# Two edge convolutions of a graph network: edge harmonics applied on rows instead of on transposed columns

### What is the reference?

```python
# layer 3 (L2); layer 2 is alike, with a mean over the edges of a node, and an extra output column alpha
h0, h1 = x0 @ W_l1_0 * z / 8, einsum('nuc,uw->nwc', x1, W_l1_1) * z / sqrt(32)   # 64 scalars, 32 vectors
w  = silu(edge_features @ W_fc1 / sqrt(NEF)) @ W_fc2 / sqrt(RN)                   # 192 gates an edge
w0, w1, w2, w3 = split(w, [64, 128, 160])
e0, e1 = h0[edge_src], h1[edge_src]
y0, y1 = edge_attr[:, :1], edge_attr[:, 1:]                                       # 1 + 3 harmonics an edge
m0a = w0 * e0 * y0
m0b = w3 * einsum('eui,ei->eu', e1, y1) / sqrt(3)
m1a = (w1 * e0)[:, :, None] * y1[:, None, :]
m1b = w2[:, :, None] * (e1 * y0[:, :, None])
mid_s, mid_v = concatenate([m0a, m0b], 1), concatenate([m1a, m1b], 1)
ns, nv = segment_sum(mid_s, edge_dst), segment_sum(mid_v, edge_dst)
o0, o1 = _fctp_scalar_attr(ns, nv, z, W_l2_0, W_l2_1)                             # times z of the target
```

### Which lines change?

The harmonics and z are multiplied first, on rows (`EY`). ScalarE scales the source rows by the first of the four products (`scale`), VectorE forms the dot product with the other three (`dot`), and both write a row of 256 columns (`B`) that is transposed in two full halves. Block-diagonal weights of 128x128 take the place of the three component-wise matmuls and of the six selection matmuls; two products with the gates replace twelve and the two sums. The part of the output that has a direction is multiplied by the three harmonics on rows afterwards (`outer`). In the first pass normalisation moves from VectorE to ScalarE. Source rows are fetched three groups ahead instead of two, z two groups ahead. The longer removed parts can be read in the code above. Left out below are the set-up of buffers and counts, the host's packing of weights, and `turned_out`, `hidden`, `gates_out`, `statistics` and `factors`.

```diff
     "e0": {"w1": (P, 4 * S), "w2": (96, 8 * S), "w4": (96, 8 * 96),
...
-    "e1": {"fc1": (P, P), "fc2": (P, 192), "l1": (HALF, 2 * 3 * 96), "l2": (96, 4 * AW),
-           "gather": (P, 6 * 96)},
+    "e1": {"fc1": (P, P), "fc2": (P, 2 * P), "l1": (P, 2 * P), "l2": (P, 2 * (D + 1 + V))},
...
             def _(pool):
-                z_ahead = 2 if norm else 1
-                for g in (0, 1):
+                for g in range(2):
                     ga.index_of(pool, At.of(g))
-                    if g < z_ahead:
-                        gz.index_of(pool, At.of(g))
+                    gz.index_of(pool, At.of(g))
                     for t in range(T):
                         ga.fetch(pool, At.of(g), t)
-                        if g < z_ahead:
...
+                        gz.fetch(pool, At.of(g), t)
+
+                def rows_free(at):
+                    if norm:
+                        pool.wait_ge(relued.sem, relued.at(at))
+                    else:
+                        pool.wait_ge(scaled.sem, scaled.at(at))
+                        pool.wait_ge(vr_made.sem, vr_made.at(at))
+
+                rows_free(At.of(0))
+                ga.index_of(pool, At.of(2))
+                for t in range(T):
+                    ga.fetch(pool, At.of(2), t)
+
+                def body(at):
+                    more, z_more = at.within(-3, n), at.within(-2, n)
+                    if more:
+                        rows_free(at.next())
+                        ga.index_of(pool, at.back(-3))
                     if z_more:
-                        if not norm and at.has(1):
-                            pool.wait_ge(sc.u_ready.sem, sc.u_ready.at(at.back(1)))
-                        gz.index_of(pool, at.back(-z_ahead))
+                        pool.wait_ge(weighed.sem, weighed.at(at))
+                        gz.index_of(pool, at.back(-2))
                     if at.within(1, n):
                         sc.index_of(pool, at.back(1))
                     for t in range(T):
-                        if rows_more:
-                            ga.fetch(pool, at.back(-2), t)
+                        if more:
+                            ga.fetch(pool, at.back(-3), t)
                         if z_more:
-                            gz.fetch(pool, at.back(-z_ahead), t)
+                            gz.fetch(pool, at.back(-2), t)
                         if at.within(1, n):
                             sc.add(pool, at.back(1), t)
-                walk(pool, n, body, lag=1, ahead=2)
+                walk(pool, n, body, lag=1, ahead=3)
                 for g in (n - 1, n - 2):
                     pool.wait_ge(sc.added.of(At.of(g)), sc.added.at(At.of(g)))
 
...
+                def relu(at):
+                    act.wait_ge(means.sem, means.at(at))
+                    act.activation(sd[at.b][:, :], mv[at.b][:, :, 1], ACT.Sqrt, bias=eps[:, 0:1]).then_inc(std.sem, 1)
+                    act.wait_ge(inv.sem, inv.at(at))
+                    if at.has(2):
+                        act.wait_ge(scaled.sem, scaled.at(at.back(2)))
+                        act.wait_ge(vr_made.sem, vr_made.at(at.back(2)))
+                    for t in range(T):
+                        act.activation(HN[at.b][:, t, :], ga.rows[at.b][:, t, :], ACT.Relu, bias=nm[at.b][:, t:t + 1],
+                                       scale=rs[at.b][:, t:t + 1]).then_inc(relued.sem, 1)
+                def scale(at):
+                    wait_rows(act, at)
+                    act.wait_ge(weighed.sem, weighed.at(at))
+                    if at.has(2):
+                        act.wait_ge(turned.sem, turned.at(at.back(2)))
+                    act.activation(B[at.b][:, :, D:D + S], row[at.b][:, :, 0:S], ACT.Copy).then_inc(scaled.sem, 1)
+                    for t in range(T):
+                        y0 = EY[at.b][:, t, 0:1]
+                        act.activation(B[at.b][:, t, 0:S], row[at.b][:, t, 0:S], ACT.Copy, scale=y0
+                                       ).then_inc(scaled.sem, 1)
+                        act.activation(B[at.b][:, t, S:D].rearrange("p (i u) -> p i u", i=3),
+                                       row[at.b][:, t, S:D].rearrange("p (u i) -> p i u", i=3), ACT.Copy, scale=y0
+                                       ).then_inc(scaled.sem, 1)
...
                 def finish(at):
+                    if at.has(2):
+                        act.wait_ge(sc.merged.sem, sc.merged.at(at.back(2)))
                     for h in range(2):
                         act.wait_ge(mixed.sem, mixed.at(at, h + 1))
-                        if norm:
...
+                        act.activation(sc.U[at.b][:, 2 * h:2 * h + 2, 0:n_out],
+                                       FB[h][:, 0:2 * NF].rearrange("p (t c) -> p t c", t=2)[:, :, 0:n_out], ACT.Copy
+                                       ).then_inc(part_out.sem, 1)
+                for g in (0, 1):
+                    if norm:
+                        relu(At.of(g))
+                    scale(At.of(g))
+                    if g == 0:
+                        hidden(At.of(0))
+                        turned_out(At.of(0))
+                        gates_out(At.of(0))
+                def body(at):
+                    more = not at.last(n)
+                    if at.has(1):
+                        sc.act(act, at.back(1))
+                    if more:
+                        hidden(at.next())
+                        turned_out(at.next())
+                    if norm and at.within(-2, n):
+                        relu(at.back(-2))
+                    finish(at)
+                    if more:
+                        gates_out(at.next())
+                    if at.within(-2, n):
+                        scale(at.back(-2))
+                    if at.last(n):
+                        sc.act(act, at)
+                walk(act, n, body, ahead=2)
...
+                def weigh(at):
+                    dve.wait_ge(gz.here.of(at), gz.here.at(at))
+                    dve.wait_ge(ed_in.of(at), ed_in.at(at))
+                    if at.has(2):
+                        dve.wait_ge(scaled.sem, scaled.at(at.back(2)))
+                        dve.wait_ge(vr_made.sem, vr_made.at(at.back(2)))
+                        dve.wait_ge(outer_made.sem, outer_made.at(at.back(2)))
+                    dve.tensor_tensor(EY[at.b][:, :, :], ED[at.b][:, :, :], gz.rows[at.b][:, :, :].broadcast_to([P, T, 4]),
+                                      ALU.mult).then_inc(weighed.sem, 1)
...
-                def products(at, m):
...
+                def dot(at):
+                    wait_rows(dve, at)
+                    dve.wait_ge(weighed.sem, weighed.at(at))
+                    if at.has(1):
+                        dve.wait_ge(dotted.sem, dotted.at(at.back(1)))
+                    dve.tensor_tensor(VR[:, :, :].rearrange("p t (u i) -> p t u i", i=3),
+                                      row[at.b][:, :, S:D].rearrange("p t (u i) -> p t u i", i=3),
+                                      EY[at.b][:, :, 1:4].unsqueeze(2).broadcast_to([P, T, V, 3]), ALU.mult
+                                      ).then_inc(vr_made.sem, 1)
+                    dve.wait_ge(vr_made.sem, vr_made.at(at))
+                    if at.has(2):
+                        dve.wait_ge(turned.sem, turned.at(at.back(2)))
+                    dve.tensor_reduce(B[at.b][:, :, D + S:2 * P], VR[:, :, :].rearrange("p t (u i) -> p t u i", i=3),
+                                      AX.X, ALU.add).then_inc(dotted.sem, 1)
+                def products(at):
                     dve.wait_ge(gate_out.sem, gate_out.at(at))
                     if at.has(2):
                         dve.wait_ge(mixed.sem, mixed.at(at.back(2)))
-                    products(at, 0)
...
+                    for h in range(2):
+                        dve.wait_ge(filled.sem, filled.at(at, h + 1))
+                        dve.tensor_tensor(GG[at.b][:, h, :], LB[h][:, :], WW[at.b][:, h, :], ALU.mult
+                                          ).then_inc(made.sem, 1)
+                def outer(at):
+                    for h in range(2):
+                        dve.wait_ge(part_out.sem, part_out.at(at, h + 1))
+                        if at.has(1):
+                            dve.wait_ge(sc.u_ready.sem, sc.u_ready.at(at.back(1), h + 1))
+                        a = FB[h][:, 0:2 * NF].rearrange("p (t c) -> p t c", t=2)[:, :, n_out:NF]
+                        dve.tensor_tensor(TMP[:, 2 * h:2 * h + 2, :].rearrange("p t (u i) -> p t u i", i=3),
+                                          a.unsqueeze(3).broadcast_to([P, 2, V, 3]),
+                                          EY[at.b][:, 2 * h:2 * h + 2, 1:4].unsqueeze(2).broadcast_to([P, 2, V, 3]),
+                                          ALU.mult).then_inc(outer_made.sem, 1)
+                    for h in range(2):
+                        dve.wait_ge(outer_made.sem, outer_made.at(at, h + 1))
+                        u = sc.U[at.b][:, 2 * h:2 * h + 2, S:D]
```

(232 more changed lines are left out.)

127 lines of the change are left out of this document (23 added, 104 removed).

### What did one profiled run look like?

One profiled execution on the slowest core, in us unless ns is written; L12 is line 12 of the kernel. 1 busy time (PEld: TensorE's weight loads), 2 busy tenths in 40 slices (PEclk: granted clock), 3 DMA queues, 4 the chain that ended last, 5 costly groups with the idle time before them and its releaser, 6 DMA issues. The chain is left out here.

```text
span 8437.3 us, 133981 instructions
## 1 busy us (share of the span) xinstructions
PE 7599.4 (90%) x36856; PEld 4087.5 (48%) x36856; DVE 6837.9 (81%) x11773; ACT 2832.3 (34%) x6378; POOL 5450.8 (65%) x3973
## 2 busy tenths in 40 slices
PE   8799999978999789888888797999999999999998
PEld 7744444435555588865555693333333333333332
DVE  6677777767777699964454587999999999999998
ACT  6622222223333477742222482222222222222221
POOL 0034334347777434357777206999999999999997
PEclk9999999988888788889999898999999999999999
DMA  8812222222222344432222486777777777777775
GB/s 316 320 35 39 37 38 38 37 36 48 47 48 48 84 160 159 162 97 47 47 46 47 155 299 222 261 262 248 256 254 252 258 256 254 256 248 258 252 258 194
DMA packets 639737, 1345.55 MB, mean 159 GB/s; under 512 B 123100, under 2 KB 239772, under 8 KB 639272
## 3 DMA queue, kind: packets, MB, share of 16 engines
q1 hardware_dynamic: 437736, 1068.26, 36.2%
q0 software_dynamic: 180320, 177.17, 12.4%
q10 hardware_dynamic: 21600, 99.17, 3.3%
HBM read 1038.53 MB, written 305.67 MB: 159 GB/s over the span
## 5 line engine op out<-in xcount | busy, mean ns | idle before, releaser
L1441 POOL TENSOR_TENSOR e_rs<-e_rs,e_a 128x1024 f32<-128x1024 f32 x784 | 2001.0, 2683 | 43.3 <-DMA e_rs<-e_spill_s 25.4
L1649 DVE TENSOR_TENSOR e_rv<-e_rv,e_a 128x1536 f32<-128x1536 f32 x392 | 1517.4, 3871 | 21.1 <-DMA e_rv<-e_spill_v 21.1
L568 POOL DMA_INDIRECT table_X<-e_so,e_si x392 | 643.5, 1642 | 818.9 <-ACT e_so L545 549.8
L1730 PE MATMUL e_acc<-e_rv,e_w 128*64 128x512 f32 x2352 | 814.1, 626 | 181.4 <-DVE e_rv L1649 181.4
L1730 PE MATMUL e_acc<-e_rs,e_w 128*64 128x512 f32 x3136 | 926.1, 602 | 4.9 <-POOL e_rs L1441 4.9
L1062 DVE TENSOR_TENSOR e_pq<-e_ww,e_gb 96x512 f32<-96x512 f32 x588 | 376.4, 679 | 572.0 <-PE e_gb L1141 570.6
L831 PE MATMUL e_acc<-e_f,e_w 96*96 96x512 f32 (+3 forms) x2548 | 798.2, 607 | 0.0
L1739 PE MATMUL e_acc<-e_ft,e_w 128*32 128x512 f32 x4704 | 752.3, 599 | 0.4 <-DVE e_ft L1643 0.4
L1643 DVE TENSOR_TENSOR e_ft<-e_tb,e_a 128x1536 f32<-128x1536 f32 x392 | 683.8, 1744 | 6.6 <-PE e_tb L1715 6.4
L1643 DVE TENSOR_TENSOR e_ft<-e_tb,e_xv 128x1536 f32<-128x1536 f32 x392 | 682.5, 1741 | 0.0
L1133 PE MATMUL e_eb<-e_xt,e_w 80*96 80x512 f32 (+1 forms) x1176 | 604.0, 638 | 19.9 <-DVE e_sv L1067 19.9
(11 more groups left out here) (191 smaller groups left out, 15884.4 us busy)
## 6 DMA issues: line engine op xcount, KB each, us to landing
e_rs<-e_spill_s SPq DMA_DIRECT2D x784, 512.0 KB, 5.7
e_rv<-e_spill_v SPq DMA_DIRECT2D x1568, 192.0 KB
table_H<-n_h ACTq DMA_DIRECT2D x98, 640.0 KB, 3.0
e_xv<-e_spill_v SPq DMA_DIRECT2D x196, 192.0 KB, 4.6
table_AGG<-n_zero ACTq DMA_DIRECT2D x49, 648.0 KB
n_a<-table_AGG SPq DMA_DIRECT2D x98, 324.0 KB, 3.8
n_x<-in_X SPq DMA_DIRECT2D x49, 640.0 KB, 7.7
table_X<-n_y SPq DMA_DIRECT2D x49, 640.0 KB, 4.7
```

What stands on the lines that cost most here:

```text
L568: pool.indirect_dma_start(self.core.d[self.table], bass.IndirectOffsetOnAxis(ap=self.index[at.b][:, t:t + 1], axis=0), self.out[at.b][:, t ...
L1441: pool.tensor_tensor(o, o, A0[at.b][:, :].unsqueeze(1).broadcast_to([P, 2, GR]), ALU.mult).then_inc(ss_made.sem, 1)
L1649: dve.tensor_tensor(RV[c % 4][:, :, :], RV[c % 4][:, :, :], A1[at.b][:, :, :], ALU.mult).then_inc(vv_made.sem, 1)
L1730: ins = pe.matmul(AS[S * half:S * (half + 1), :], lhs, rhs, start=j < 2, stop=True, skip_group_check=True)
```

### How long did it take before?

| | value |
|---|---|
| time, median of 3 runs | 8440.26 us (8433.23 to 8443.75) |
| profiled execution, its own time | 8439.02 us |
| span of its profile | 8437.3 us |
| busy over the span | PE 90%, DVE 81%, POOL 65%, ACT 34% |
| first edge convolution (L1 of the network), 1900 to 2400 us | PE 452, DVE 383, ACT 190, POOL 373 us busy of 500; granted clock 0.88 |
| second one, 3860 to 4600 us | PE 627, DVE 365, ACT 202, POOL 558 us busy of 740; granted clock 0.92 |
| waits of POOL for ACT and for a DMA, first one, 2100 us to its end (37 groups) | 9.4 + 33.8 us |
| VectorE, compare and placing of a group, first one | compare 0.69; early 0.68, rank 0.69, own 0.22, off 0.22 and 0.16, own 0.16, target 0.17 us |

### What did the forecast say?

GpSimd, issuing twelve indirect transfers per 512 edges, was taken to bound both edge passes. 8440 + 163 (second-pass wait) + 91 (first-pass wait) - 30 (old waits) - 10 (weight loading) = 8654 us, range 8560 to 8740.

### What happened to the run time?

The kernel now needs 2.0% more time.

The changed kernel takes 8602.9 us (8590.95 to 8603.98, 4 runs) against 8436.74 us for the kernel before on the same chip (8414.79 to 8443.75, 4 runs): ratio 1.0198, 95% interval 1.0177 to 1.0219. It is slower, by 166 us.

The account below looks back on a forecast made before the run.

Parts of the forecast that it names:

- That GpSimd bounds both passes, and that relief of TensorE and VectorE frees little: Both edge passes: GpSimd's twelve indirect transfers per 512 edges stay; removed TensorE and VectorE work lies behind them, freeing little.
- The way of the wait: Both passes: late z delays VectorE's product, then ScalarE's scaling (second) or VectorE's placing (first), which GpSimd's next turn needs.
- The term that was too large: Second pass: GpSimd's index copy moves from 4229.27 to 4232.7, costing 3.4 us a group, 163 us over 48 groups.
- 1.9 us a group, 91 us: First pass: scatter's index copy waits for compare and placing behind the z product, 2316.0 against 2314.06.
- 30 us of old waits: First pass: scattered waits, about 0.6 us a group, 30 us, are freed by the change.
- Weight loading, 10 us less: Over the two passes: 10 us of weight loading is saved.
- TensorE's clock: Edge passes: TensorE at a lower granted clock fits inside the longer period, so no time was added for it.

### Why was the prediction right, and which term was too large?

**Main cause.** In both edge passes GpSimd, with twelve indirect transfers a group of 512 edges, sets the period. The change made its next turn depend on the end of its present one: the last z fetch for the group two ahead stands near the end of the turn, and work that GpSimd waits for is queued behind that z on VectorE and ScalarE. GpSimd waits 3.2 us a turn for this in the second pass (70.1 us in 22 turns) and 1.9 us in the first (79.8 us in 41). With z fetched one group earlier and nothing else changed, the kernel took 8408.98 us instead of 8602.9, 25 us less than the kernel before (8433.86): the late z is the whole loss of 166 us.

**That GpSimd bounds both passes, and that relief of TensorE and VectorE frees little.** Right. TensorE's busy time in the second pass fell from 424.6 to 294.75 us of 500 and VectorE's from 245.7 to 95.2, and the time did not fall. (These 500 us hold fewer turns after the change, by the count of transfers to the table 24.5 and 21.8; a turn asks for 17.3 and 13.6 us of TensorE, after the change at a lower clock, and for 10.0 and 4.4 us of VectorE.) With the wait taken out, all that work removed is worth 25 us of 8434. With the z fetches taken off GpSimd altogether (one plain transfer a group from SyncE's queue), the new arithmetic reached 8149 us and the old 8270 us: 121 us of gain were there, hidden behind GpSimd.

**The way of the wait.** Right in both passes, step by step. A fetch was said to land 1.85 us after its issue ends; it took 1.83. Nine scaling copies were put at 2.7 us; they took 2.63. From the end of the z fetch to GpSimd's next index copy 4.95 us were forecast; 5.01 were measured. With compare and placing moved ahead of the wait on VectorE's queue, the first pass alone recovered (1093.9 to 1009.5 us), the second not.

**The term that was too large: 3.4 us a group, 163 us, for the second pass.** It measured 105 us, 2.1 us a group, and this is most of the distance between the forecast 8654 us and 8603. The arrival was right; the moment from which the wait was counted was not. In the kernel before, timeline of POOL:

```profile
4228.04 1.83 POOL L568 DMA_INDIRECT table_X<-e_so,e_si  x1 [0.30 <-issue]
4229.27 0.79 POOL L460 COPY e_gi<-cols_src 128x4 int32 x1
```

These two rows overlap: the row of the index copy begins while the transfer before it still runs (until 4229.87), and ends 0.19 us after that. After the change the same copy, which now starts out of a wait, takes 0.18 us (mean of 22: 183 ns). So about 0.6 us of the 0.79 were waiting already, and were counted twice, 29 us in all. Another 0.4 us came back inside the turn: over the whole pass a z fetch took 957 ns instead of 1028 (four a turn), and the three transfers to the table that start before the last z fetch 1625 instead of 1672. 3.4 - 0.6 - 0.4 = 2.4 us, and in the middle of the pass the mean period did go from 20.5 to 22.9 us. Over all 49 groups it is 2.1 us, because the last four turns, which fetch less or nothing, did not get longer.

**First pass.** The wait was put at 1.9 us a group, 91 us, less 30 us of old waits, 61 us in all; 64.8 us were measured. Both terms hold in the trace: GpSimd waited 95.4 us for placing in this pass, and its waits for landing transfers and for ScalarE at the transfers to the table fell from 45.7 to 25.6 us. That the 91 us fit so well is in part luck. Compare and placing took 2.96 us (2320.43 to 2323.39 in the kernel after), not 3.3, and the turn from which the wait was counted held an old wait of its own:

```profile
2311.30 1.61 POOL L568 DMA_INDIRECT table_AGG<-e_so,e_si  x1 [0.90 <-DMA table_AGG<-e_so,e_si]
```

Its copy therefore stood 3.66 us behind the z fetch, where the mean of the pass is 3.29. The two errors nearly cancel: 1.8 us later on average (5.08 against 3.29), 1.9 forecast.

**Weight loading, 10 us less.** The rest of the span outside the two passes is 5 us shorter, which is less than stretches of equal code differ by: what stands behind the second edge pass became 20 us shorter, what stands ahead of the first 18 us longer. The term cannot be told from nothing.

**TensorE's clock.** It was said to cost nothing, which is right. The granted clock fell from 0.92 to 0.69 in the second pass, where TensorE's busy share went from 85% to 59%, and the run without the late z had 0.72 and was faster than the kernel before. One turn of the kernel after in stretches (from:to, length, then busy us of PE, PEld, DVE, ACT and POOL, granted clock, DMA share and GB/s):

```profile
4219.00:4230.00 11.00, 1.64 (x4) 0.38 (x2) 0.17 (x1) 0.56 (x1) 8.79 (x8) 0.78 0.22 30
4231.00:4236.00 5.00, 5.00 (x13) 3.17 (x14) 2.04 (x4) 2.92 (x10) 1.47 (x4) 0.50 0.24 66
...
4240.00:4244.00 4.00, 4.00 (x13) 1.86 (x11) 1.21 (x4) 1.63 (x3) 3.14 (x3) 1.00 0.24 39
```

After about 10 us without work TensorE starts its turn at a granted clock of 0.50, the lower of its two levels (1.2 GHz), and ends it at 1.00 (2.4 GHz). Matmuls of 512 columns took 1136 ns on average in the first part of the turn and 592 in the last (groups by form, 4000 to 4600 us):

```profile
L1178 PE MATMUL e_mlp<-e_at,e_w 12*128 12x512 f32 x54 | 55.9, 1136 | 0.0
...
L1190 PE MATMUL e_lb<-e_xt,e_w 128*128 128x512 f32 x104 | 48.9, 592 | 0.0
```

The Trainium skill describes such a gate in "TensorE: Matmul & The Clock Gate", under "Part 1: The HAM clock gate": 1.2 GHz after idleness, 2.4 GHz once the engine has been busy; the rows agree. The lower clock takes back part of the time that the lighter arithmetic frees, on an engine that does not set the period.

### What carries over to other kernels?

When a change adds a wait on data that the engine that sets the period delivers, ask in which slot of its turn it delivers it and what of its own next turn is queued behind that wait on the other engines: in-order queues turn one late load of 4 bytes a row into a wait of the engine that issued it. A buffer that is already free can be filled one turn earlier: that cost no memory here and was worth 194 us (8603 to 8409). And when a wait is priced against a row of the trace, look whether the row overlaps the one before it: its start is then not the time at which the engine was free.

### What did the runs show of the hardware?

- The row of an indirect transfer ends long before its data are there. VectorE started 1.83 us after the row of the z fetch that it waited for had ended; with z by SyncE's queue, a transfer to the table started 2.61 us after the row of the one before had ended (4016.82 to 4019.43), with GpSimd's own restart in it. From issue to landing, the kernel after shows medians of 2.5 us for a z fetch and 3.5 us for a transfer that adds to the table (3900 to 4400 us). The Trainium skill says why the row ends early in "Perfetto Trace Analysis", under "DMA Instruction — SWDGE (GPSIMD)": the reported end is that of making descriptors, not of moving data. The Trainium skill gives about 2.0 us of fixed cost for such a DMA in "DMA: Bandwidth & Descriptors", under "Anatomy of one DMA — SWDGE (gpsimd) path"; both medians here are longer.
- The long rows among GpSimd's transfers stand beside certain instructions of VectorE. In the second pass of the kernel before, 3900 to 4400 us, 51 of the 291 rows of indirect transfers were over 0.15 us longer than the median of their kind. Every one of the 51 ran beside the compare, the sum `e_sv<-e_sv` or the subtraction `e_ah<-e_at,e_ah` on VectorE, and of the 202 rows beside none of these not one was long. These three read SBUF alone; beside the products with the gates, which read PSUM as well, transfers kept their time. Two of them, timeline of VectorE in the kernel before; the long z fetch at 4226.44 (1.30 us) and the long transfer to the table at 4228.04 (1.83 us) ran beside these:

```profile
4226.21 1.41 DVE L1075 TENSOR_TENSOR e_sv<-e_sv 96x512 f32<-96x512 f32 x2
4227.68 0.69 DVE L506 TENSOR_TENSOR e_sm<-e_sr,cols_dst 128x512 f32<-128x512 int32 x1
```

  The change removes the sum and the subtraction, and in the kernel after the mean times of that stretch are 1624 ns instead of 1705 (transfers to the table) and 957 instead of 1039 (z fetches). How busy VectorE and TensorE are is not the cause as such: with the old arithmetic and z by SyncE's queue they were busier still (280 and 452 us of 500), and a transfer to the table took 1617 ns. A row beside the compare is not always long (in the kernel after none of 5 was). No run here moved one of these instructions alone, so what makes a transfer long is not shown. With the late z gone the shorter transfers are about 17 us of the 21 us by which the second pass beats that of the kernel before (0.35 us less of GpSimd's busy time a group, 49 groups).
- In the first pass GpSimd waited less for its transfers to the table with placing first than with z three ahead: 4.5 against 43.0 us from 1900 to 2800 us, and the pass was 18 us shorter, though z was late for VectorE in the one and not in the other. In the kernel after no such wait stands in that stretch. Why a transfer of that table at times takes 1 us longer to land is open.
